# Mixed order of the token tiles, and pooled keys by 64 products of 384 columns

## What was changed

The tiles are taken in another order: the table PLACE puts local tiles at places 15, 17, 19, 20, 23, 24 (and the two that are own and local at 22 and 27), own tiles at 0, 4, 8, 12, 18, 22, 27, 28, and pooled tiles elsewhere, so the last three places are pooled tiles. Each step from 11 to 34 has one unit of projection: half of a query tile, or one local tile. The key and value weights are loaded in steps 9 to 12, before in 10, 12, 14 and 16. The pooled projection moves from step 30 to step 34. Its rotated keys are made with the weights stationary and 8 x 48 pooled columns moving: every frequency's column set is multiplied with all 16 frequencies' weights, and VectorE keeps for each row only its own sixteenth (a multiplication with a 0/1 mask and a sum). The rotation's second half uses a swapped, negated copy of the weights, made by VectorE in step 31. The keys land in the layout that attention wants, so the old transposition of pooled keys is gone.

```diff
-        is_own = lambda t: t % 4 == 0
-        is_local = lambda t: t >= NTR
-        on_act = [t < NTR and t % 4 >= 2 for t in range(NT)]
+        PLACE = {0: 0, 4: 4, 8: 8, 12: 12, 18: 16, 28: 20, 22: 24, 27: 28,
+                 15: 25, 17: 26, 19: 27, 20: 29, 23: 30, 24: 31}
+        others = iter([i for i in range(NTR) if i % 4])
+        ORDER = [PLACE[t] if t in PLACE else next(others) for t in range(NT)]
+        is_own = lambda t: ORDER[t] % 4 == 0
+        is_local = lambda t: ORDER[t] >= NTR
+        OWN = [t for t in range(NT) if is_own(t)]
+        LOCAL = [t for t in range(NT) if is_local(t)]
+        TURNED = [t for t in range(NT) if is_own(t) or is_local(t)]
+        on_act = [t not in TURNED and (t - len([u for u in TURNED if u < t])) % 3 != 0 for t in range(NT)]
...
-        kvstep = lambda t: t + 3
-        QFIRST = {0: 11, 4: 13, 8: 15, 12: 17, 16: 19, 20: 23, 24: 27, 28: 31}
-        qparts = lambda t: 2 if t in (16, 20) else 1
...
-        PPSTEP, KPSTEP, NSTEP = 30, 32, 37
+        KVSTEP = {15: 19, 17: 20, 19: 23, 20: 24, 22: 25, 23: 28, 24: 29, 27: 30}
+        QFIRST = {0: 11, 4: 13, 8: 15, 12: 17, 18: 21, 22: 26, 27: 31, 28: 33}
+        qstep = lambda t, seg: QFIRST[t] + seg
+        ktstep = lambda t: KVSTEP[t] + 2
+        qtstep = lambda t: qstep(t, 1) + 3
+        SWSTEP, PPSTEP, NSTEP = 31, 34, 38
...
-                if s in (10, 12, 14, 16):
-                    i = s // 2 - 5
+                if s in (9, 10, 11, 12):
+                    i = s - 9
                     wait_norm(e, s)
                     e.dma_start(out=wkvb[:, 4 * i:4 * i + 4, :],
...
                 if s == PPSTEP:
-                    e.wait_ge(s_te, gbase[NTR])
...
+                    e.wait_ge(s_te, gbase[NT])
                     for k in range(KD):
-                        op = e.matmul(pv(2560, 128, 0, NPOOL), XP[:, k, 0, :],
-                                      wkvb[:, k, 0:256].rearrange("p (j x) -> p j x", j=HKV)[:, :, 0:32],
+                        e.matmul(pv(0, 256, 0, NPOOL), XP[:, k, 0, :], wkvb[:, k, 256:512],
+                                 start=(k == 0), stop=(k == KD - 1))
+                    for k in range(KD):
+                        op = e.matmul(pv(256, NPOOL), wkvb[:, k, 0:128], XP[:, k, 0, :],
                                       start=(k == 0), stop=(k == KD - 1))
                     op.then_inc(s_pp)
...
-                    for i in range(16):
-                        for cs in range(2):
-                            for k in range(KD):
-                                geo = wkvb[:, k, 0:256].rearrange("p (j x) -> p j x", j=HKV)[:, :, 32:64] \
-                                    .rearrange("p j (t d) -> p t j d", t=2)[:, :, :, i]
-                                op = e.matmul(pv(2048 + 128 * cs + 8 * i, 8, 0, NPOOL), XP[:, k, 1 + 2 * i + cs, :],
-                                              geo, start=(k == 0), stop=(k == KD - 1))
+                    e.wait_ge(s_sw, 2)
+                    for cs in range(2):
+                        for k in range(KD):
+                            w_ = wkvb[:, k, 128:256] if cs == 0 else wsw[:, k].rearrange("p j t i -> p (j t i)")
+                            for h in range(2):
+                                op = e.matmul(pv(512 * (1 + h), 8 * NPOOL), w_,
+                                              XP[:, k, 1 + 16 * h + cs:1 + 16 * h + cs + 15:2, :],
+                                              start=(cs == 0 and k == 0), stop=(cs == 1 and k == KD - 1))
                     op.then_inc(s_pp)
...
+                if s == SWSTEP:
+                    wait_norm(e, 27)
+                    e.wait_ge(d_wkv, 64)
+                    wgeo = wkvb[:, :, 128:256].rearrange("p k (j t i) -> p k j t i", j=HKV, t=2)
+                    e.tensor_scalar(out=wsw[:, :, :, 0, :], in0=wgeo[:, :, :, 1, :], scalar1=-1.0, scalar2=None,
+                                    op0=ALU.mult).then_inc(s_sw)
+                    e.tensor_copy(wsw[:, :, :, 1, :], wgeo[:, :, :, 0, :]).then_inc(s_sw)
                 if s == PPSTEP + 1:
...
+                    e.wait_ge(s_pp, 2)
+                    e.tensor_tensor(
+                        out=kall.rearrange("p (h i c) -> p h i c", h=2, i=8),
+                        in0=pv(512, 1024).rearrange("p (h x) -> p h x", h=2)[:, :, 0:8 * NPOOL]
+                            .rearrange("p h (i c) -> p h i c", i=8),
+                        in1=ocm[:].rearrange("p (h i) -> p h i", h=2).unsqueeze(3).broadcast_to([128, 2, 8, NPOOL]),
+                        op=ALU.mult).then_inc(s_kp)
+                    e.wait_ge(s_kp, 1)
+                    e.tensor_reduce(out=kgeo[:], in_=kall.rearrange("p (i c) -> p c i", i=16), axis=AX.X,
                                     op=ALU.add).then_inc(s_kp)
+                    e.wait_ge(s_kp, 2)
+                    for j in range(HKV):
+                        p0 = 64 * (j % 2) + 32
+                        e.tensor_copy(KT2[p0:p0 + 32, j // 2, LW:LW + NPOOL], kgeo[32 * j:32 * j + 32, :]
+                                      ).then_inc(s_kp)
```

More of the change, by code:

```diff
@@ L66, in host_shared_weights @@
     wkv_cat = np.concatenate(
-        [np.concatenate([W['Wk_sem'][:, j * DDS:(j + 1) * DDS],
-                         W['Wk_geo'][:, j * DDG:(j + 1) * DDG]], 1) for j in range(HKV)]
-        + [np.asarray(W['Wv'], np.float32)], 1)
+        [np.asarray(W[name], np.float32) for name in ('Wk_sem', 'Wk_geo', 'Wv')], 1)
     wo = np.asarray(W['Wo'], np.float32).reshape(H, DV, D)[HEADS]
@@ L285, in build_program @@
+        is_own = lambda t: ORDER[t] % 4 == 0
[4 more added lines that the diff above has]
+        on_act = [t not in TURNED and (t - len([u for u in TURNED if u < t])) % 3 != 0 for t in range(NT)]
         XD = NT - sum(on_act)
         POOLG = ((0, 6), (6, 5), (11, 5))
-        ngr = [3 * (not is_local(t)) + 4 * (is_own(t) or is_local(t)) for t in range(NT)]
+        ngr = [3 * (not is_local(t)) + 4 * (t in TURNED) for t in range(NT)]
@@ L301, in build_program @@
-        b7 = [u for s in range(NSTEP) for u in
[L302 to L306, removed]
+        xslot = lambda t: TURNED.index(t) % 3
+        KVSTEP = {15: 19, 17: 20, 19: 23, 20: 24, 22: 25, 23: 28, 24: 29, 27: 30}
@@ new lines, in build_program @@
+        QFIRST = {0: 11, 4: 13, 8: 15, 12: 17, 18: 21, 22: 26, 27: 31, 28: 33}
[3 more added lines that the diff above has]
+        SWSTEP, PPSTEP, NSTEP = 31, 34, 38
+        b7 = [u for s in range(NSTEP) for u in
+              [("k", t, 0) for t in LOCAL if ktstep(t) == s]
+              + [("q", t, g) for t in OWN if qtstep(t) == s for g in range(2)]]
+        qsegs = [(t, seg) for t in OWN for seg in range(2)]
@@ L313, in wait_xnT_free @@
         def wait_xnT_free(e, t):
[L315 to L319, removed]
+            k = TURNED.index(t) - 3
+            if k >= 0 and is_own(TURNED[k]):
+                e.wait_ge(s_q, qsegs.index((TURNED[k], 1)) + 1)
+            elif k >= 0:
+                e.wait_ge(s_kv, LOCAL.index(TURNED[k]) + 1)
         NW, NSIDE = 32, 7
@@ L365, in sync_program @@
             e.dma_start(out=xt_[0], in_=IN['xb'][0:128]).then_inc(d_x[0], 16)
-            e.dma_start(out=xt_[1], in_=IN['xb'][128:256]).then_inc(d_x[1], 16)
-            for t in range(2, NT):
+            for t in range(1, NT):
                 if t >= NX:
                     wait_norm(e, t - NX)
-                e.dma_start(out=xt_[t % NX], in_=IN['xb'][128 * t:128 * (t + 1)]).then_inc(d_x[t % NX], 16)
+                e.dma_start(out=xt_[t % NX], in_=IN['xb'][128 * ORDER[t]:128 * (ORDER[t] + 1)]).then_inc(d_x[t % NX], 16)
                 if t == 5:
@@ L379, in sync_program @@
                     e.dma_start(out=nmk[:], in_=IN['nmask']).then_inc(d_nm, 16)
+                    e.dma_start(out=ocm[:], in_=IN['own_col']).then_inc(d_nm, 16)
                     e.dma_start(out=wgf[:], in_=IN['wg'].rearrange("k p c -> p k c")).then_inc(d_wg, 16)
@@ L438, in gpsimd_program @@
                                 in_=IN['wkv'][4 * i:4 * i + 4].rearrange("k p c -> p k c")).then_inc(d_wkv, 16)
[L439 to L454, removed]
+                for n, t in enumerate(OWN):
+                    if qstep(t, 1) + 1 == s:
+                        j = ORDER[t] // 4
+                        e.wait_ge(s_qf, 2 * n + 2)
+                        if n >= 2:
+                            e.wait_ge(s_qr, 4 * (n - 1))
+                        rope(qf[n % 2], qswp[n % 2], H, qtc_v[:, 16 * j:16 * (j + 1)],
+                             qts_v[:, 32 * j:32 * (j + 1)], s_qr, n)
+                for n, t in enumerate(LOCAL):
+                    if KVSTEP[t] + 1 == s:
+                        i = ORDER[t] - NTR
+                        e.wait_ge(s_kb, n + 1)
+                        if n >= 3:
+                            e.wait_ge(s_kr, 4 * (n - 2))
+                        rope(kbf[n % 3], kswp[n % 3], HKV, ktc_v[:, 16 * i:16 * (i + 1)],
+                             kts_v[:, 32 * i:32 * (i + 1)], s_kr, n)
```

(90 more changed lines are left out.)

63 lines of the change are left out of this document (19 added, 44 removed).

## The computation

```python
q_sem = split(x @ Wq_sem, H, DS)
k_sem = split(x @ Wk_sem, HKV, DS)
q_geo = split(x @ Wq_geo, H, DG)
k_geo = split(x @ Wk_geo, HKV, DG)
v = split(x @ Wv, HKV, DV)
q_geo = _rope(q_geo, pos, ROPE_BASE)
k_geo = _rope(k_geo, pos, ROPE_BASE)
pool = lambda a: jnp.concatenate([a[:, :, :remote].reshape(Bq, HKV, nblk, MB, a.shape[-1]).mean(axis=3), a[:, :, remote:]], axis=2)
k_sem2, k_geo2, v2 = (pool(k_sem), pool(k_geo), pool(v))
scores = q_sem @ k_sem2 / sqrt(32) + q_geo @ k_geo2 / sqrt(32)   # masked, then softmax, times v2, times Wo
```

## Where the time went without the edit

| | |
|---|---|
| time, median of 3 runs | 1503.41 us (1502.72 to 1504.56) |
| the profiled execution | 1503.68 us, span 1502.1 us |
| span of the cores | 1493.6 to 1502.1 us |
| TensorE busy | 1330.7 us (89%) |
| VectorE busy | 562.6 us (37%) |
| ScalarE busy | 349.7 us (23%) |
| GpSimd busy | 225.6 us (15%) |
| chain that ended last | TensorE 76%, DMA 8%, VectorE 6%, issue 5%, ScalarE 4% |

### Profiler output for the unedited kernel

How to read it: one execution, slowest core, us unless ns; L and a number is a source line. 1 busy time by engine, 2 the same in 40 slices (tenths; PEclk the granted TensorE clock), 3 DMA queues, 4 the chain that set the end, 5 groups by cost and what they waited for, 6 DMA issues and landing times.

```text
span 1502.1 us, 21198 instructions; the slowest of 8 cores (1493.6 to 1502.1 us)
## 1 busy us (share of the span) xinstructions
PE 1330.7 (89%) x7883; PEld 645.5 (43%) x7883; DVE 562.6 (37%) x895; ACT 349.7 (23%) x646; POOL 225.6 (15%) x193
## 2 busy tenths in 40 slices
PE   2267895599989999999999999999999999999993
PEld 1134473244554444444444444444444444444441
DVE  6647803698862000132032042042142132142187
ACT  4547623445662111100100100100100100100132
POOL 1022402043343000000000000000000000000067
PEclk9999977699989999999999999999999999999997
DMA  9978305822316983913904804804804805801167
GB/s 238 277 210 241 130 3 146 142 84 86 113 58 92 163 125 52 156 18 53 158 15 59 151 14 66 145 14 71 142 13 78 138 10 80 141 4 31 42 209 238
DMA packets 45523, 157.90 MB, mean 105 GB/s; under 512 B 5360, under 2 KB 16240, under 8 KB 38000
## 3 DMA queue, kind: packets, MB, share of 16 engines
q0 software_dynamic: 31696, 86.72, 36.1%
q1 hardware_dynamic: 13728, 69.83, 13.9%
HBM read 226.48 MB, written 16.78 MB: 162 GB/s over the span
## 4 chain that ended last, share of the span: by engine, by line
PE 76%; DMA 8%; DVE 6%; issue 5%; ACT 4%; POOL 0%; DVEq 0%; POOLq 0%; ACTq 0%; SPq 0%
PE PSA L853 28%; PE PSA L838 28%; PE PSA L580 6%; PE PSA L604 5%; DMA arena<-xb 3%; PE PSA L530 2%; DMA arena<-we 2%; DMA arena<-wu 2%; DMA arena<-wq 2%; PE PSA L661 1%; PE PSA L523 1%; PE PSA L597 1%; PE PSA L569 1%; PE PSA L756 1%; ACT arena L1257 1%
## 5 line engine op out<-in xcount | busy, mean ns | idle before, releaser
L853 PE MATMUL PSA<-arena 128*128 128x512 bf16 x2048 | 445.0, 379 | 6.1 <-DVE arena L1046 4.8
L838 PE MATMUL PSA<-arena 128*128 128x512 bf16 x2048 | 444.0, 379 | 2.1 <-ACT arena L1123 1.1
L853 PEld LDWEIGHTS PSA<-arena 128*128 128x128 bf16 x2048 | 199.9, 98 | 249.9 <-issue 11.0
L838 PEld LDWEIGHTS PSA<-arena 128*128 128x128 bf16 x2048 | 200.0, 98 | 245.0 <-issue 4.7
L1057 DVE TENSOR_TENSOR arena<-PSA,arena 128x512 f32<-128x512 f32 x256 | 176.8, 690 | 231.1 <-PE PSA L853 230.9
L1257 ACT ACTIVATE arena<-PSA 128x1024 bf16<-128x1024 f32 x64 | 65.6, 1024 | 771.9 <-PE PSA L838 771.9
L1046 DVE TENSOR_TENSOR arena<-arena 128x1024 bf16<-128x1024 bf16 x64 | 44.3, 692 | 502.8 <-ACT arena L1257 502.8
L604 PE MATMUL PSA<-arena 128*128 128x512 bf16 x384 | 101.9, 393 | 16.9 <-DMA arena<-wq 13.7
L580 PE MATMUL PSA<-arena 128*128 128x512 bf16 x512 | 111.3, 379 | 3.2 <-DMA arena<-we 3.2
L499 POOL DMA_DIRECT2D arena<-wu x59 | 31.4, 533 | 431.4 <-PE PSA L838 431.4
L866 DVE BATCH_NORM_STATS2 stat<-arena 128x6 f32<-128x512 f32 x128 | 78.9, 679 | 24.2 <-DMA arena<-xb 24.0
(11 more groups left out here) (129 smaller groups left out, 967.5 us busy)
## 6 DMA issues: line engine op xcount, KB each, us to landing
arena<-xb SPq DMA_DIRECT2D x40, 1024.0 KB, 9.1
arena<-wu POOLq DMA_DIRECT2D x64, 512.0 KB, 14.1
arena<-wd POOLq DMA_DIRECT2D x8, 4096.0 KB, 30.5
arena<-we POOLq DMA_DIRECT2D x4, 2048.0 KB, 27.2
x1sp<-arena SPq DMA_DIRECT2D x8, 1024.0 KB, 4.2
arena<-x1sp SPq DMA_DIRECT2D x8, 1024.0 KB, 7.7
out<-arena SPq DMA_DIRECT2D x14, 512.0 KB, 4.5
arena<-wq POOLq DMA_DIRECT2D x8, 512.0 KB, 14.4
```

The costliest lines, as they stand in the source:

```text
L838: op = e.matmul(pv(512 * pb, 512), wub[m % NWU][:, k, :], xn2Tv[:, k, 512 * seg:512 * (seg + 1)], start=(k == 0), stop=(k == KD - 1))
L853: op = e.matmul(pv(512 * (4 + c), 512), hv[:, k, 128 * tt:128 * (tt + 1)], wdb[g % 2][:, k, 512 * c:512 * (c + 1)], start=(k == 0), stop=( ...
```

## Measured

Run time went down by 1.3%.

The changed kernel takes 0.9871 of the time of the kernel before (95% interval 0.9852 to 0.9891), which by this ratio is about 1484.5 us against 1503.9 us: 19.4 us less. The two executions compared are 1482.24 and 1484.99 us; two others, in which some cores of a die were held at a lower clock, are left out. The profiled execution took 1484.99 us with a span of 1483.4 us.

A forecast was written before the change was run, and what follows sets the result against it. TensorE, with holes, was taken to bound the opening stage. Terms 8 (products) + 6 (holes) + 3 (rotation) - 2 (exposed VectorE work) = 15 us earlier, so 1503.4 - 15 = 1488 us, range 1480 to 1497.

The forecast's parts named there:

- The pooled products: Opening stage, pooled keys: 512 products of 8 columns (18.59 us) become 64 of 384 (10.5 us), saving about 8 us of TensorE.
- The holes: Opening stage, TensorE idle 19.3 us in three stretches: local projections, one per step from 11 to 34, win back 6 us.
- Hiding the last query tile's rotation behind the pooled products: End of the opening stage: this rotation, now hidden, wins back about 3 us of TensorE's holes of 220 to 240 us.
- VectorE's mask, sum and small copies: Very end of the opening stage: added VectorE work, of which some 2 us are exposed before the attention begins.
- The way to the other side: Opening stage: holes of 13.3 us from 100 to 150 us double, 384-column products at half speed; about 1509 us, slower 0.06.

## Review

### Why the prediction was right, and where it was not

The prediction was 1488 us, range 1480 to 1497, faster; about 1484.5 us was measured. The main cause of the outcome is that TensorE, the limit of the opening stage, gets through it 21.3 us earlier (mean of eight cores), by two changes that each gain by themselves. The pooled keys by 64 products of 384 columns, put alone into the old kernel, gave a ratio of 0.9941 and closed the stage 8.6 us earlier. The new order of tiles with the old 512 products gave 0.9938 and closed it 10.2 us earlier, once the loads that would have run beside those products were held back.

**The pooled products: right in size, for a reason I had not seen.** The prediction priced 64 products of 384 columns at 10.5 us and the saving at 8 us. They took 10.4 us, and the block shrank by 8.5 us. But I took the 18.59 us as the plain cost of 512 small products. They cost 13.7 us at the pace at which they started; TensorE's granted clock fell from 1.00 to 0.50 within them. This was tested: with the same 512 products made 48 columns wide, from columns side by side, the clock stayed at 1.00, they took 13.7 us in the mean of the cores (18.0 before), and the kernel became faster by about 7 us (ratio 0.995); 8 columns from the same copy gave 0.999. So some 4 of the 8 us come back with the clock, and some 3 come from the smaller number of products. The low clock also lay on the eight projection products behind the block, 2.89 us in place of 1.89, a saving that the prediction did not have.

The Trainium skill, "TensorE: Matmul & The Clock Gate", section "Part 1: The HAM clock gate", has TensorE's clock at 1.2 or 2.4 GHz, set by how busy the engine has been. The two levels agree with the granted clock of 0.50 and 1.00. Here the engine lost its clock within a block in which the profile shows it busy throughout.

**The holes: about right in size, but the sum had no term for the clock.** I forecast that projections spread one per step would win back 6 us of TensorE's idle time. Outside the pooled block the profiled pair differs by 11.4 us, and the idle time there fell by 7.0 us (25.1 to 18.1), of which about 1 us lies behind the last projection; so this term came out about as forecast. The other 4.4 us are busy time that became shorter, which the sum put at nothing. Most of it is the clock: behind a hole of 2.4 us at 134 us the kernel before ran at 0.50 from 136 to 138 us, and again behind the pooled block, while the changed kernel holds 1.00 in the windows from 100 us to the end of the pooled products. These two stretches at half clock last some 6 us together, which by my estimate is 3 us of the 4.4; the rest is not traced. The prediction read its holes from stretches in which the clock was 0.97 in the mean and passed over that.

**The end of the stage: two small terms, both wrong, that nearly cancel by luck.** Hiding the last query tile's rotation behind the pooled products was to bring 3 us. In the kernel before, that rotation already ran beside projections (GpSimd, 232.0 to 236.0 us); what TensorE waited for at the end were the last local keys and ScalarE's copies. Between the last work before the tail and the mean of V there were 5.7 us before (241.0 to 246.7) and are 4.3 us after (222.5 to 226.8), so it brought 1.4: two query tiles' transpositions now stand there, each but the first waiting 0.93 us for ScalarE's copy. VectorE's mask, sum and small copies were to expose 2 us; they expose none. VectorE's timeline in the changed kernel:

```profile
222.77 0.96 DVE L964 TENSOR_TENSOR arena<-PSA,ocm 128x768 f32<-128x768 f32 x1 [12.01 <-PE PSA L663]
223.83 1.44 DVE L971 TENSOR_REDUCE kgeo<-arena 128x48 f32<-128x768 f32 x1
225.37 0.81 DVE L976 CAST arena<-kgeo 32x48 bf16<-32x48 f32 x4
```

It ends at 226.2 us, while TensorE is still at those transpositions, and the attention starts at 230.2 us behind ScalarE's copy of the mean of V.

**The way to the other side did not happen.** I feared that the earlier key weights and ScalarE's order would double the holes between 100 and 150 us, and that the strided 384-column products would run at half speed. (Added to the forecast, the 13.3 and 10 us of this make 1511 us; the prediction says 1509.) The holes there shrank from 13.3 to 7.2 us, and the products ran at 0.16 us each: their columns lie in runs of 48 side by side.

**What the prediction did not see: the two parts are not independent.** It added them. The order alone, with the 512 small products behind the last projection, gained only some 6 us (ratio 0.996): the loads that follow that projection then run beside the block, and TensorE stood still for 6.9 us in three holes 128 products apart. With those loads held back the holes went and the products took 18.4 instead of 25.0 us. The 64 products, an eighth of the instructions, run beside the same loads without a hole, so at the new place they are worth 15 us (25.0 less 10.3), not 8. That the loads bring these holes is shown, and each ends 1.1 to 1.6 us after a packet of instructions has landed; how the loads delay these packets was not tried.

### What to carry to other kernels

Before pricing a block of small products, look at the granted clock inside it and behind it: a block that is busy from end to end can be running at half clock. Here both ways of widening the products, 48 columns each in the same number or 384 columns in an eighth of the number, kept the clock at 1.00 for the block and for what followed. A long block of small products is also long in instructions, so moving it beside heavy loads can eat up part of what the move gains (here 6.7 of 10.2 us); check what loads start at the new place. Where one kind of work can be done while data still arrives, one unit per step beats two per step at the end.

### What the runs showed of the hardware that was not expected

- Products of 48 columns that are 8 columns gathered 128 bytes apart, read six times over, took 93 ns from start to start, at a granted clock of 0.98 and of 0.50 alike (35 stand in a window of 3 us at either); 48 columns side by side took 25.0 ns. For 8 columns the gathering made little difference at 1.00 (26.7 ns gathered, 25.0 ns side by side). The Trainium skill, "SBUF — State Buffer", section "Door 1: The DMA port swizzle", says that accesses staying in one 16-byte line run at full rate and each step to a new line pays. The 48-column runs are in line with it; the 8-column runs do not show it.
- TensorE's clock fell from 1.00 to 0.50 while the engine was busy without a break, on 512 products of 8 columns and on 512 of 48 gathered columns, and it stayed at 1.00 on 512 of 48 columns side by side and on 64 of 384.
- TensorE stood still for 1.2 to 3.9 us at a time, every 128 products with their weight loads, beside DMA engines with a busy share of about 1.0. Beside idle ones it did not on products that slowed from 26.7 to 40 ns each, and did for 0.15 to 0.64 us on products that stayed at 25 ns. Each time it went on 1.1 to 1.6 us after a packet of the instruction queue had landed.
